# A 512-step recurrence in chunks of 16: how its border is put together, and where far slopes, a reciprocal and diagonals are made

**Trace summary.** One profiled execution on the slowest core, in us unless ns is written; L12 is line 12 of the kernel. 1 busy time (PEld: TensorE's weight loads), 2 busy tenths in 40 slices (PEclk: granted clock), 3 DMA queues, 4 the chain that ended last, 5 costly groups with the idle time before them and its releaser, 6 DMA issues.

```text
span 1484.4 us, 29667 instructions
## 1 busy us (share of the span) xinstructions
PE 1125.4 (76%) x8846; PEld 734.7 (49%) x8846; DVE 1023.4 (69%) x5224; ACT 830.6 (56%) x2661; POOL 357.9 (24%) x363
## 2 busy tenths in 40 slices
PE   6998998998998997056655666556665566589996
PEld 3665665666666776033333333333333333268995
DVE  3555555556545555699999998999998989854344
ACT  3555555565642443066666666666666666634552
POOL 4765676666742001000000000000000000014214
PEclk9999999999999997555555555555555555589999
DMA  4000000000000111250000000000000000002211
GB/s 179 1 2 1 1 1 2 1 1 1 1 8 1 39 40 48 62 194 9 9 9 9 7 9 8 9 7 9 9 8 9 7 9 8 3 1 68 82 52 50
DMA packets 54991, 36.29 MB, mean 24 GB/s; under 512 B 31392, under 2 KB 50728, under 8 KB 54064
## 3 DMA queue, kind: packets, MB, share of 16 engines
q1 hardware_dynamic: 52336, 30.94, 7.2%
q0 software_dynamic: 1536, 3.15, 0.7%
q10 hardware_dynamic: 960, 0.31, 0.2%
HBM read 18.91 MB, written 13.97 MB: 22 GB/s over the span
## 4 chain that ended last, share of the span: by engine, by line
DVE 42%; PE 12%; issue 4%; ACT 1%; DMA 1%; SPq 1%; DVEq 0%; ACTq 0%; POOLq 0%; POOL 0%
DVE level L1245 13%; DVE partial L1245 8%; DVE slope L1245 6%; DVE y L1245 5%; DVE step_w L1245 5%; PE bank L1033 2%; PE bank L1048 2%; PE bank L993 2%; PE bank L1004 2%; PE bank L879 1%; PE bank L885 1%; DVE prods L1245 1%; DVE xw L1533 1%; DVE x_rows L1245 0%; DVE tab L1242 0%
## 5 line engine op out<-in xcount | busy, mean ns | idle before, releaser
L503 POOL TENSOR_SCALAR probs<-probs,row_stats 128x512 f32<-128x512 f32 (+3 forms) x256 | 273.5, 1083 | 144.7 <-DVE row_stats L1258 144.6
L1756 ACT ACTIVATE probs<-masked,row_stats 128x512 f32<-128x512 f32 (+3 forms) x256 | 141.5, 554 | 166.3 <-DVE row_stats L1151 165.5
L1873 ACT ACTIVATE w<-level,y 4x2 f32<-4x2 f32 x512 | 151.2, 295 | 145.1 <-DVE y L1245 126.8
L1885 ACT ACTIVATE tau<-w,partial,slope 4x1 f32<-4x1 f32 x480 | 185.1, 386 | 51.9 <-DVE partial L1245 9.6
L541 POOL TENSOR_TENSOR rho<-level,neg_half 4x1 f32<-4x1 f32 x1 | 0.5, 537 | 690.6 <-DVE level L1528 690.6
L851 PE MATMUL bank<-kg_all,mem 64*128 64x32 f32 x248 | 59.3, 400 | 108.9 <-ACT mem L1857 108.9
L1245 DVE SCALAR_TENSOR_TENSOR level<-slope,w,partial 4x36 f32<-4x36 f32 (+15 forms) x512 | 116.9, 228 | 26.9 <-DVE partial L1245 3.5
L1245 DVE SCALAR_TENSOR_TENSOR slope<-now,w,slope 4x80 f32<-4x80 f32 (+14 forms) x512 | 131.0, 256 | 1.5 <-issue 0.3
L1245 DVE SCALAR_TENSOR_TENSOR partial<-now,step_w,level 4x36 f32<-4x36 f32 (+15 forms) x512 | 116.7, 228 | 19.3
L1151 DVE CUSTOM_DVE_ANT_0 masked<-bank,mask 128x512 f32<-128x512 f32 (+3 forms) x256 | 115.0, 486 | 7.6 <-PE bank L616 6.5
L616 PE MATMUL bank<-qk_pair 64*128 64x256 f32 (+3 forms) x512 | 106.5, 493 | 13.2 <-DVE row_stats L1151 12.3
(11 more groups left out here) (324 smaller groups left out, 2370.6 us busy)
## 6 DMA issues: line engine op xcount, KB each, us to landing
scratch_gram<-gram SPq DMA_DIRECT2D x3, 768.0 KB, 3.8
weights<-in_W SPq DMA_DIRECT2D x2, 1024.0 KB, 12.8
gg_rows<-scratch_g SPq DMA_DIRECT2D x128, 4.0 KB, 1.6
gg_rows<-scratch_gm SPq DMA_DIRECT2D x128, 4.0 KB, 1.6
vv_rows<-scratch_vt SPq DMA_DIRECT2D x128, 8.0 KB, 1.7
weights<-in_we SPq DMA_DIRECT2D x1, 2048.0 KB, 9.1
spare<-in_we SPq DMA_DIRECT2D x1, 2048.0 KB, 13.8
scratch_y<-vT_all SPq DMA_DIRECT2D x8, 256.0 KB, 2.3
```

The lines of the kernel that those rows point to most:

```text
L503: pool.tensor_scalar(probs[:, i % SLOTS, hh, 0:W], probs[:, i % SLOTS, hh, 0:W], row_stats[:, i % 8, hh, 2:3], None, ALU.mult).then_inc(pr ...
L1756: act.activation(probs[:, i % SLOTS, hh, 0:W], masked[:, i % 2, hh, 0:W], ACT.Exp, bias=row_stats[:, i % 8, hh, 0:1], scale=-1.0, accum_ou ...
L1873: act.activation(w[:, :, t:t + 1], level[:, 2 * t + 1:2 * t + 2].unsqueeze(1).to_broadcast([B, 2, 1]), ACT.Sqrt, bias=y[:, t:t + 1], scale ...
L1885: act.activation(tau[:, t + 1:t + 2], w[:, 0, t:t + 1], ACT.Sqrt, bias=partial[:, new:new + 1], scale=slope[:, half, t, new:new + 1]).then ...
```

**Old kernel.**

| what | value |
|---|---|
| time, median of 3 | 1486.1 us (1486.07 to 1487.14) |
| the profiled execution | 1486.25 us, its span 1484.4 us |
| busy VectorE (DVE) | 1023.4 us, 69% |
| busy TensorE (PE) | 1125.4 us, 76% |
| busy ScalarE (ACT) | 830.6 us, 56% |
| busy GpSimd (POOL) | 357.9 us, 24% |
| two borders in succession (xw at 1001.16 and at 1021.81) | 20.65 us apart |

**Reference program.**

```python
def step(M, kv):
    k_t, v_t = kv
    v_pred = jnp.einsum('bf,bfd->bd', k_t, M)
    surprise = jnp.linalg.norm(v_t - v_pred, axis=-1, keepdims=True)
    delta = k_t[:, :, None] * v_t[:, None, :]
    M = M + eta_c[None, :, None] * surprise[:, :, None] * delta
    return (_ln2(M), None)          # normalise M over both of its axes
M0 = jnp.zeros((b, f, d), dtype=x.dtype)
M, _ = jax.lax.scan(step, M0, (kT, vT))
q = _phi(jnp.einsum('btd,fd->btf', x_norm, Wq))
mem_out = jnp.einsum('btf,bfd->btd', q, M)
```

**Modification.**

- The constants that are added to the 15 later `level` numbers (`floors`) are scaled by ScalarE and added by TensorE in the bank; VectorE's operation for it goes. ScalarE copies the 15 pairs of numbers in one go.
- Slopes of rows 1 to 7 are now summed in a bank: TensorE writes the table's slopes there by an identity matmul behind the products, at the end of the chunk before, and adds to them. Step 0 of VectorE reads them from the bank. ScalarE copies only row 0.
- The products of the border are summed in a two-column piece and a 48-column piece, before in two 32-column pieces.
- The variance columns of the far rows are added by TensorE in `far_rows` (five matmuls more).
- `w_diag` is made by GpSimd, one step at a time, and no longer by VectorE after steps 3 and 5.
- The reciprocal for `rho` is taken one step earlier in its argument, and stands between `partial` and `level` of step 3.
- The far slopes are taken back before `level` of step 7, not after it.
- One ScalarE copy (`vv_next`) is moved from step 14 to step 10.

```diff
 # GpSimd
+            for c in range(NCH):
+                for u in range(BY_PE):
+                    if c >= 1:
+                        pool.wait_ge(slope_out, 2 * c - 1)
+                    pool.wait_ge(w_made, c * CH + u + 1)
+                    pool.tensor_scalar(w_diag[:, u, :], ident[0:B, 0:B], w[:, 0, u:u + 1], None, ALU.mult).then_inc(diag_made, 1)
 # TensorE
+            def of_var(out, rows):
+                for b in range(B):
+                    pe.matmul(out, pick[:, B - 1 - b:2 * B - 1 - b], three(prods[:, b, 2, :], rows), start=False, stop=False)
 # TensorE, far_rows
+                    of_var(far_3d[:, :, CH - NEAR - 1:], slice(NEAR, CH))
+                    pe.matmul(far_3d[:, :, CH - NEAR - 1:], of_sequence[:, :], three(turns[:, 2, :], slice(NEAR, CH)), start=False,
+                              stop=False)
 # TensorE, start of a chunk
-                    pe.matmul(banks[5][0:B, 0:NEAR * CH], of_sequence[:, :], spread[:, 0:NEAR, :].rearrange("p t u -> p (t u)"),
-                              start=True, stop=True).then_inc(slope_out, 1)
+                    pe.wait_ge(slope_ready, 2 * c + 1)
+                    pe.matmul(first_slopes, of_sequence[:, :], spread[:, 0, :], start=True, stop=True).then_inc(slope_out, 1)
+                    pe.matmul(near_slopes[:, 1:NEAR, 0:CH], of_sequence[:, :], spread[:, 1:NEAR, :], start=False,
+                              stop=True).then_inc(slope_out, 1)
 # TensorE, end of a chunk, ahead of the matmuls that take the last w
                     for b in range(B):
-                        pe.matmul(banks[2][0:B, 0:2 * CH], pick[:, B - 1 - b:2 * B - 1 - b],
-                                  prods[:, b, 0:2, :].rearrange("p a j -> p (a j)"), start=(b == 0), stop=False)
-                        m = pe.matmul(p_and_var, pick[:, B - 1 - b:2 * B - 1 - b], prods[:, b, 0:3:2, :], start=(b == 0), stop=False)
+                        pe.matmul(p_q_first, pick[:, B - 1 - b:2 * B - 1 - b], prods[:, b, 0:2, 0:1], start=(b == 0), stop=False)
+                    for b in range(B):
+                        m = pe.matmul(p_q_var, pick[:, B - 1 - b:2 * B - 1 - b], prods[:, b, :, :], start=(b == 0), stop=False)
+                    pe.wait_ge(tab_in[1 - half], landed(c + 1))
+                    pe.matmul(near_slopes, ident[0:B, 0:B], slope[:, 1 - half, 0:NEAR, 1:NR:2], start=True, stop=False)
+                    of_var(near_slopes[:, :, CH:NU], slice(0, NEAR))
                     m.then_inc(base_done, 1)
 # TensorE, the border
+                    pe.wait_ge(floors_made, c + 1)
+                    pe.matmul(p_q_var[:, 1, 1:CH], ident[0:B, 0:B], floors[:, 1:CH], start=False, stop=False)
                     pe.wait_ge(turned, c + 1)
+                    pe.matmul(p_q_first, of_sequence[:, :], turns[:, 0:2, 0:1], start=False, stop=True).then_inc(products_done, 1)
+                    pe.matmul(p_q_var, of_sequence[:, :], turns[:, :, :], start=False, stop=True).then_inc(products_done, 1)
+                    pe.matmul(near_slopes[:, :, CH:NU], of_sequence[:, :], three(turns[:, 2, :], slice(0, NEAR)), start=False, stop=False)
 # VectorE, border and steps
-                counted(stt(level[:, 3:2 * CH:2], const_now[:, 1:CH, 0], level[:, VAR:VAR + 1], minus_q[:, 1:CH], ALU.mult,
-                            ALU.add))
                 for t in range(CH):
+                    if t == RHO_STEP + 1:
+                        dve.reciprocal(rho[:, 2:3], tau[:, RHO_STEP:RHO_STEP + 1]).then_inc(rho_inverted, 1)
+                    if t == BY_PE + 1:
+                        take_far_back()
+                        far_at = done
                     add_linear(t)
                     if t == BY_PE + 1:
-                        take_far_back()
+                        dve.wait_ge(scan_chain, far_at)
                     turn_slopes(t)
-                    if t == HANDED[0] - 1:
-                        hand_over(0, HANDED[0])
-                    if t == HANDED[1] - 1:
-                        hand_over(*HANDED)
-
-                    if t == RHO_STEP:
-                        dve.reciprocal(rho[:, 2:3], tau[:, RHO_STEP:RHO_STEP + 1]).then_inc(rho_inverted, 1)
```

More of the change, by code:

```diff
@@ L48, in seq_postln_kernel @@
     LIN_W = 3 * CH
-    NEAR, BY_PE, HANDED = 8, 6, (4, 6)
+    NEAR, BY_PE = 8, 6
     MEM_STEPS = (5, 7, 8, 9)
-    RHO_STEP = 3
+    RHO_STEP = 2
     START_TAU = 2.0 ** -40
@@ L177, in seq_postln_kernel @@
             lin = sb("lin", [P, CH], scope=A)
+            floors = sb("floors", [B, CH], scope=A)
             w_diag = sb("w_diag", [B, BY_PE, B], scope=A)
@@ L261, in seq_postln_kernel @@
             sem, "kv_prods_done products_done slope_parts slope_out slope_kept scan_chain y_made w_made T_made tau_made".split())
-        partial_made, slope_ready, rescaled, rho_inverted, rho_made, rho_out, rho_kept, mem_scaled, wT_done, wT_kept = map(
-            sem, "partial_made slope_ready rescaled rho_inverted rho_made rho_out rho_kept mem_scaled wT_done wT_kept".split())
+        floors_made, diag_made, partial_made, slope_ready, rescaled, rho_inverted, rho_made, rho_out, rho_kept, mem_scaled, wT_done, wT_kept = map(
+            sem, "floors_made diag_made partial_made slope_ready rescaled rho_inverted rho_made rho_out rho_kept mem_scaled wT_done wT_kept".split())
         w_rows_made, mem_added, mem_set, root_made, ggT_done, ggT_kept, cross_done, cross_kept, xw_made = map(
@@ L336, in parts_of @@
         def parts_of(c):
-            return 4 * c - 2
+            return 2 * c - 2
         def far_cells(c, u):
@@ L343, in far_cells, with three @@
             return z[:, NEAR - j0:nt, NEAR - j0:nu]
-        p_and_var = banks[7][0:B, 8 * CH:10 * CH].rearrange("p (a j) -> p a j", a=2)
+        p_q_var = banks[5][0:B, 8 * CH:11 * CH].rearrange("p (a j) -> p a j", a=3)
+        first_slopes = banks[5][0:B, 12 * CH:13 * CH]
+        near_slopes = banks[7][0:B, 8 * CH:8 * CH + NEAR * NU].rearrange("p (t u) -> p t u", t=NEAR)
+        p_q_first = banks[2][0:B, 0:2].rearrange("p (a j) -> p a j", a=2)
+        def three(ap, rows):
+            n = rows.stop - rows.start
+            return ap[:, rows].unsqueeze(2).to_broadcast([P, n, 3])
         def far_slopes(c):
@@ L539, in _ @@
                                    mean.unsqueeze(1).to_broadcast([P, CH, CH]), ALU.mult).then_inc(tab_pool, 1)
+            pool.wait_ge(mem_set, 1)
+            for c in range(NCH):
[4 more added lines that the diff above has]
+                    pool.tensor_scalar(w_diag[:, u, :], ident[0:B, 0:B], w[:, 0, u:u + 1], None, ALU.mult).then_inc(diag_made, 1)
             pool.wait_ge(rescaled, NCH)
@@ L782, in add_outer @@
                 pe.matmul(banks[4][0:F, :], w_rows[:, :], vv_rows[:, half, :], start=False, stop=True).then_inc(mem_added, 1)
+            def of_var(out, rows):
+                for b in range(B):
+                    pe.matmul(out, pick[:, B - 1 - b:2 * B - 1 - b], three(prods[:, b, 2, :], rows), start=False, stop=False)
             def far_rows(c):
-                pe.wait_ge(slope_parts, parts_of(c) + 3)
+                pe.wait_ge(diag_made, c * BY_PE + 1)
+                if c >= 1:
+                    pe.wait_ge(slope_parts, parts_of(c) + 2)
                 cells = (CH - NEAR) * (NU - NEAR - 1)
@@ L790, in far_rows @@
                 if c >= 1:
-                    pe.matmul(far.rearrange("p (t u) -> p t u", t=CH - NEAR)[:, :, 0:CH - NEAR - 1], of_sequence[:, :],
-                              spread[:, NEAR:CH, NEAR + 1:CH], start=False, stop=False)
+                    far_3d = far.rearrange("p (t u) -> p t u", t=CH - NEAR)
+                    pe.matmul(far_3d[:, :, 0:CH - NEAR - 1], of_sequence[:, :], spread[:, NEAR:CH, NEAR + 1:CH], start=False, stop=False)
+                    of_var(far_3d[:, :, CH - NEAR - 1:], slice(NEAR, CH))
+                    pe.matmul(far_3d[:, :, CH - NEAR - 1:], of_sequence[:, :], three(turns[:, 2, :], slice(NEAR, CH)), start=False,
+                              stop=False)
                 for u in range(BY_PE):
-                    if u == HANDED[0]:
-                        pe.wait_ge(slope_parts, parts_of(c) + 4)
+                    pe.wait_ge(diag_made, c * BY_PE + u + 1)
                     m = pe.matmul(far, w_diag[:, u, :], far_cells(c, u), start=False, stop=(u == BY_PE - 1))
@@ L860, in _ @@
                         pe.matmul(banks[0][of(b), 0:CH], vT_all[:, c, b, :], qg[:, b, 0:CH], start=True, stop=False)
+                    pe.wait_ge(vv_kept, 2 * c + 2)
                     pe.wait_ge(squared, c + 1)
@@ L883, in _ @@
                     m.then_inc(kv_prods_done, 1)
+                    pe.wait_ge(floors_made, c + 1)
+                    pe.matmul(p_q_var[:, 1, 1:CH], ident[0:B, 0:B], floors[:, 1:CH], start=False, stop=False)
                     pe.wait_ge(turned, c + 1)
-                    pe.matmul(banks[2][0:B, 0:2 * CH], of_sequence[:, :], turns[:, 0:2, :].rearrange("p a j -> p (a j)"), start=False,
```

(66 more changed lines are left out.)

**Effect.** The kernel now needs 0.64% more time.

The changed kernel takes 1494.35 us (median of 5, 1493.39 to 1499.33), the kernel before 1486.1 us. The ratio is 1.0064 with a 95% interval of 1.0048 to 1.0081: slower by about 8 us. The profiled execution has a span of 1492.2 us, 7.8 us more than before.

A forecast was written before the change was run, and what follows sets the result against it. One serial chain through VectorE, ScalarE and TensorE was taken as the bound. Gains of 0.55 us against 0.6 to 0.7 us lost net 0.1 us lost a chunk, 31 times about 3 to 4 us: 1490 us, range 1474 to 1504.

The forecast's parts named there:

- The loss: At each border, new matmuls queued on TensorE delay the matmul of the last w by some 0.6 to 0.7 us.
- The gains: Savings on the serial chain in steps 3, 5 and 7 and at the border, together 0.55 us a chunk.
- Step 3 without the diagonal and the reciprocal: In step 3, diagonal gone and reciprocal moved into VectorE's wait for w: 0.17 us saved.
- Step 5 without its diagonal: After step 5, VectorE no longer makes the smaller diagonal: some 0.08 us saved.
- The far slopes taken back in front of step 7: One slope operation moves ahead of step 7's level, partly into the wait for w: about 0.2 us saved.
- The border without the floors' operation: At the border, 0.13 to 0.25 us of issue and drain goes, less a slower bank read: 0.1 us saved.
- a slower read of the slopes from the bank in step 0: In step 0, VectorE's bank read was expected to be slower, reducing the border's gain to 0.1 us.
- The far rows: Five more matmuls, some 0.45 us, but an earlier start: counted as even.
- The other side: On TensorE, new matmuls overlap better and the last w doesn't wait: 0.55 us kept 31 times, 1469 us; faster 0.33.
- The sign: For the whole kernel, slower was predicted with chance 0.50, against faster 0.33 and within 0.2% 0.17.

**Why the prediction was right in its sum and its sign, and short in its loss.**

**The main cause.** The change puts a matmul of 152 columns and four of 24 columns into TensorE's queue behind the products of the next chunk and ahead of the matmul that takes the last `w`. The border can't go on without that matmul. It starts 0.94 us after `w` is ready (967.07 against 966.13; 0.14 us before the change), and the stretch from the last step to `xw` grows from 0.487 to 1.302 us, 31 times: 25 us. With these matmuls moved to where TensorE waits anyway, and nothing else altered, the kernel took 1469.1 us in place of 1494.4 (two sessions; by the two profiles alone the gain is 0.80 us a border, also 25 us); with the same matmuls added to the kernel before, it took 1512.1 us in place of 1488.2. By the Trainium skill, "PSUM — Partial Sum Buffer", section "Engine vs sequencer instructions", TensorE's matmuls start and complete in program order, while a weight load may overlap matmuls in flight; the trace agrees, since the matmul of `w` starts at 967.07, 0.41 us after the first 24-column matmul that stands ahead of it in the program.

**The loss was foreseen, but sized at 0.6 to 0.7 us; it is 0.815 us.** The prediction counted 1.65 us of queue by columns, at 0.103 us for 32. The trace has 1.93 us from the first product to the matmul of `w`: the tiny ones take 0.20 us as counted, the four of 48 columns 0.73 us against 0.62, the one of 152 columns 0.59 us against 0.5, the four of 24 columns 0.41 us against 0.32. What the count by columns left out is about 0.1 us for each of the last three kinds (0.11, 0.09 and 0.09 us). For the 48 columns the trace shows where it goes: within the kind the matmuls start 0.16 us apart, nearly the pace that was counted, while the last one starts 0.29 us ahead of the matmul of 152 columns (965.78 to 966.07). From the tiny ones to the 48 columns no such loss shows. The queue is 0.28 us longer than counted and the loss only about 0.17 us, because a second miss made up for part of it: the estimate let the matmul of `w` start as soon as `w` was ready, while before the change it started 0.14 us after that, and this time is now spent in the queue. This term is nearly the whole error of the forecast: 1490 us was given and 1494.35 us measured, and 0.8 in place of the 0.65 us in the middle of that estimate is 0.15 us a chunk, 31 times 4.7 us.

**The gains were put at 0.55 us a chunk; the trace gives 0.61 us, and 0.55 us net of steps that got slower.** Step 3 without the diagonal and the reciprocal: 0.17 said, 0.149 measured. Step 5 without its diagonal: 0.08 said, 0.058 measured. The far slopes taken back in front of step 7: 0.2 said, 0.26 measured over steps 6 and 7, of which 0.23 us a chunk (7.2 us of the kernel's time) come from this move alone in the kernel before. The border without the floors' operation: 0.1 said, 0.146 measured. This last sum held back something for a slower read of the slopes from the bank in step 0; it isn't there, the operation on 126 numbers takes 0.33 us from either place and step 0 takes 1.21 us in both kernels. That the sum agrees so well is partly luck: its terms are off by 0.02 to 0.06 us, and the 0.045 us by which steps 1 and 2 got longer were not in it.

**The far rows were counted as even.** That holds: with five more matmuls they come in time (ScalarE has copied them out of the bank by 977.82, VectorE takes them at 978.14), and VectorE doesn't wait for them.

**The other side was said to need new matmuls that overlap better than their columns say.** They overlap worse. Had the last `w` not waited for them, 1469 us was the forecast, a gain of 17 us; with them out of its way the measured time is 1469.1 us, which is 19 us less than the kernel before in the same session (15 to 25 us by the interval of the ratio), and 0.54 us less from one `xw` to the next, 17 us in all. That the two times are the same to 0.1 us is luck; that the gains are worth about 17 us is borne out. So the change is a gain of some 17 to 19 us with one placement that costs 25 us.

**The sign was close.** The forecast of a slower kernel was the difference of two estimates, 0.65 us lost and 0.55 us gained a chunk, and the first was off by more than their difference. It was off in the direction that made the kernel slower still; an error as large the other way would have turned the sign. So there was luck in the sign, and the chance of 0.50 that "slower" was given allowed for it.

**What to carry to other kernels.**

Where a serial chain passes through an engine with a queue, the work that stands in the queue ahead of the chain's own instruction is on the chain, however idle the engine is elsewhere: here TensorE, idle over a third of the recurrence before the change, made the kernel slower by 0.8 us a border. Preparatory work goes where that engine waits for others anyway; the trace names those waits (3.1 us for the scaled memory, 0.56 us for `xw`). And many gains of 0.06 to 0.26 us could here be added up from the timeline beforehand, and next to their sum the placement that eats them could be seen before any run; its size was less certain than its presence.

**What the runs showed of the hardware that was not expected.**

In steps 1 to 4 VectorE's `level` takes 0.263 to 0.267 us on average in the changed kernel, 0.231 to 0.24 us before; with only the far slopes taken back earlier, and so without GpSimd's diagonals, it takes 0.233 to 0.24 us. Together with it steps 1 and 2 are 0.045 us longer. In these steps GpSimd's 0.29 us operation runs beside `level`:

```profile
971.35 0.27 DVE L1276 SCALAR_TENSOR_TENSOR level<-slope,w,partial 4x34 f32<-4x34 f32 x1
971.41 0.29 POOL L554 TENSOR_SCALAR w_diag<-ident,w 4x4 f32<-4x4 f32 x1 [1.06 <-ACT w L1904]
```

By the Trainium skill, "GPSIMD Engine Reference", section "1. Specifications", GpSimd shares its interfaces to on-chip memory with VectorE and contends with VectorE's instructions that read two inputs from there, as `level` does. The trace agrees, with one turn: in step 5 the two run side by side as well and `level` stays at 0.23 us, but there GpSimd's operation takes 0.34 us in place of 0.29:

```profile
976.08 0.23 DVE L1276 SCALAR_TENSOR_TENSOR level<-slope,w,partial 4x26 f32<-4x26 f32 x1
976.14 0.34 POOL L554 TENSOR_SCALAR w_diag<-ident,w 4x4 f32<-4x4 f32 x1 [0.91 <-ACT w L1904]
```

In steps 1 to 5 of the 32 chunks there are 160 such pairs. In 122 of them `level` takes 0.26 to 0.27 us and GpSimd's operation 0.29 to 0.30; in 37 `level` takes 0.23 to 0.24 us and GpSimd's operation 0.33 to 0.34; in the one pair that doesn't overlap both are short (0.23 and 0.28 us). So wherever the two overlap in these steps, one of them is 0.03 to 0.05 us longer, and mostly it is VectorE's. What decides which of the two pays stays open, and no run made the diagonals by themselves; the main result doesn't hang on it.

TensorE's granted clock is 0.50, its lower level of 1.2 GHz, throughout the recurrence in both kernels, though its busy time between 640 and 1290 us rose from 393.3 to 433.45 us.
